# Three of four tiles as float32r products, and degree sums shared two and two between VectorE and GpSimd

## The edit

One tile of each panel moves from `whole` to the float32r products, so that `high` and `low` have three tiles, and one tile's degree sum moves from VectorE to GpSimd. The feature arrays and buffers follow `SPLIT` and `WHOLE` in size, in the setup too.

```diff
-SPLIT, WHOLE = 2, 2
-ON_DVE = 3
+SPLIT, WHOLE = 3, 1
+ON_DVE, ON_POOL = 2, 2
...
-        sums_sb, pool_sums, columns = sb("sums_sb", [T, ON_DVE, GT]), sb("pool_sums", [T, GT]), sb("columns", [T, GT])
+        sums_sb, pool_sums, columns = sb("sums_sb", [T, ON_DVE, GT]), sb("pool_sums", [T, ON_POOL, GT]), sb("columns", [T, GT])
...
                     pool.wait_ge(low_made, n + 1)
-                    part = panel[n % slots][0:T, ON_DVE, :]
+                    part = panel[n % slots][0:T, ON_DVE:CHUNK, :]
...
                 nc.gpsimd.tensor_tensor(columns[:], sums_sb[:, 0, :], sums_sb[:, 1, :], ALU.add).then_inc(columns_step, 1)
                 pool.wait_ge(columns_step, g * 2 + 1)
-                nc.gpsimd.tensor_tensor(columns[:], columns[:], sums_sb[:, 2, :], ALU.add).then_inc(columns_step, 1)
+                nc.gpsimd.tensor_tensor(columns[:], columns[:], pool_sums[:, 0, :], ALU.add).then_inc(columns_step, 1)
                 pool.wait_ge(columns_step, g * 2 + 2)
-                nc.gpsimd.tensor_tensor(columns[:], columns[:], pool_sums[:], ALU.add).then_inc(columns_summed, 1)
+                nc.gpsimd.tensor_tensor(columns[:], columns[:], pool_sums[:, 1, :], ALU.add).then_inc(columns_summed, 1)
```

## The computation

```python
# first layer
h = item_feat @ W_item.T + b_item
b = user_feat @ W_user.T + b_user
return jax.nn.relu(adj @ h + b)
...
# second graph layer: the degrees
d_inv_sqrt = jnp.sum(A_tilde, axis=1) ** (-0.5)
A_norm = d_inv_sqrt[:, None] * A_tilde * d_inv_sqrt[None, :]
```

## Baseline

| what | value |
|---|---|
| three runs | 3328.09, 3331.68, 3310.56 us |
| profiled execution: its time | 3348.61 us |
| profiled execution: span | 3346.8 us |
| TensorE matmul busy | 3160.7 us (94%) |
| VectorE busy | 2720.0 us (81%) |
| ScalarE busy | 1626.9 us (49%) |
| GpSimd busy | 729.0 us (22%) |
| mean granted TensorE clock | 0.963 of full speed |
| read from HBM | 855.57 MB |

### Profiler output for the unedited kernel

The page is one execution under the profiler, slowest core; times in us unless marked ns, Lnnn a source line. Parts: engine busy times, 40 slices in busy tenths (PEclk is TensorE's granted clock), DMA queues, the critical chain, the costliest instruction groups (busy, mean ns, idle before and its releaser), DMA issues. The chain is left out here.

```text
span 3346.8 us, 38965 instructions
## 1 busy us (share of the span) xinstructions
PE 3160.7 (94%) x12977; PEld 2279.0 (68%) x12977; DVE 2720.0 (81%) x3044; ACT 1626.9 (49%) x1826; POOL 729.0 (22%) x586
## 2 busy tenths in 40 slices
PE   6999999999999998799976899999999999989979
PEld 4666666666666665677765788887888878864459
DVE  6999999999999998444777788888888878878871
ACT  2333333333334333455531566766666666656630
POOL 1444444444444444000011000000000000004440
PEclk8999999999999999999985799999999999989979
DMA  7998998998988996000001599999999999973227
GB/s 295 321 318 322 333 324 313 331 326 313 332 325 310 335 325 226 1 1 0 0 1 49 203 366 364 378 365 366 374 371 376 361 358 369 366 262 123 101 99 259
DMA packets 146411, 883.41 MB, mean 264 GB/s; under 512 B 17353, under 2 KB 39241, under 8 KB 145354
## 3 DMA queue, kind: packets, MB, share of 16 engines
q1 hardware_dynamic: 143226, 875.07, 71.0%
q10 hardware_dynamic: 3024, 6.29, 0.5%
HBM read 855.57 MB, written 25.72 MB: 263 GB/s over the span
## 5 line engine op out<-in xcount | busy, mean ns | idle before, releaser
L543 DVE TENSOR_TENSOR low_b<-panel_b,high_b 125x2000 fp32r<-125x2000 f32 x400 | 894.9, 2241 | 192.4 <-ACT high_b L518 179.9
L518 ACT ACTIVATE high_b<-panel_b 125x2000 fp32r<-125x2000 f32 x400 | 751.9, 1880 | 356.9 <-DMA panel_b<-in_adj_t_dram 338.4
L290 PE MATMUL bank<-panel_a,item_whole 125*128 125x500 f32 x1600 | 739.0, 584 | 14.6 <-PEq L178 14.6
L352 ACT ACTIVATE high_a<-panel_a 125x1000 fp32r<-125x1000 f32 x400 | 411.1, 1036 | 551.9 <-PE bank L297 320.8
L426 DVE TENSOR_TENSOR bank<-bank,panel_a 125x1500 f32<-125x1500 f32 x380 | 652.8, 1718 | 0.0
L489 PE MATMUL bank<-high_b,feats_high 125*128 125x500 f32 x1600 | 625.5, 391 | 5.6 <-ACT high_b L518 5.4
L381 POOL TENSOR_TENSOR pool_sums_a<-pool_sums_a,panel_a 125x500 f32<-125x500 f32 x380 | 492.4, 1296 | 629.6 <-DVE low_a L416 624.1
L491 PE MATMUL bank<-high_b,feats_low 125*128 125x500 f32 x1600 | 622.2, 389 | 0.0
L416 DVE TENSOR_TENSOR low_a<-panel_a,high_a 125x1000 fp32r<-125x1000 f32 x400 | 510.3, 1276 | 69.2 <-ACT high_a L352 41.0
L295 PE MATMUL bank<-high_a,item_high 125*128 125x500 f32 x800 | 468.5, 586 | 0.0
L290 PEld LDWEIGHTS bank<-panel_a,item_whole 125*128 125x128 f32 x1600 | 298.6, 190 | 233.1 <-issue 208.3
(11 more groups left out here) (309 smaller groups left out, 2814.0 us busy)
## 6 DMA issues: line engine op xcount, KB each, us to landing
panel_a<-in_adj_t_dram SPq DMA_DIRECT2D x400, 1000.0 KB, 6.4
panel_b<-in_adj_t_dram SPq DMA_DIRECT2D x400, 1000.0 KB, 7.0
slice_weights_dram<-weight_t_o SPq DMA_DIRECT2D x80, 250.0 KB, 2.2
weight_o<-slice_weights_dram SPq DMA_DIRECT2D x20, 1000.0 KB, 7.9
out_dram<-stream ACTq DMA_DIRECT2D x20, 256.0 KB, 6.0
item_t<-in_item_t_dram SPq DMA_DIRECT2D x5, 1000.0 KB, 13.2
stream<-in_x_t_dram SPq DMA_DIRECT2D x4, 1024.0 KB, 28.0
w_in<-in_w_in_t_dram SPq DMA_DIRECT2D x1, 2336.0 KB
```

The source lines that it names most:

```text
L290: t = nc.tensor.matmul(sums_t, whole[:, k * WHOLE + q, :], panel[n % slots][0:T, SPLIT + q, :], start=(k == 0 and q == 0), stop=False, ski ...
L352: nc.scalar.activation(high[n % HIGHS][:], panel[n % slots][0:T, 0:SPLIT, :], ACT.Copy).then_inc(high_made, 1)
L518: nc.scalar.activation(high[n % HIGHS][:], panel[n % slots][0:T], ACT.Copy).then_inc(high_made, 1)
L543: nc.vector.tensor_tensor(low[n % LOWS][:], panel[n % slots][0:T], high[n % HIGHS][:].bitcast(F32), ALU.subtract).then_inc(low_made, 1)
```

## Forecast, written ahead of the run

GpSimd's sum and VectorE's subtraction, in strict turns, bound the first pass: 4.1 us a panel, 84.5 us a group, 1690 us for 20 groups against about 1267. That 420 us more, less a little overlap, gave 3735 us, range 3640 to 3800.

## On the chip

The edit cost 9.3% of the run time.

The changed kernel takes 3647.14 us (median of 4 runs, 3634.29 to 3658.05), the kernel before 3329.89 us (median of 4). The ratio is 1.0933, with a 95% interval of 1.0894 to 1.0972: slower by 9%, or 317 us.

A forecast was written before the change was run, and what follows sets the result against it.

The forecast's parts named there:

- The main cause: First pass: GpSimd's sum and VectorE's subtraction shut each other out, each ending one whole instruction after the other.
- VectorE's work stays the same: First pass, per panel: subtraction rises to about 1716 ns, sum falls from 1718 to about 1194; 2910 before and after.
- Strict turns, one instruction of each a panel: First pass: GpSimd waits for the same panel's subtraction, the next subtraction for GpSimd; 2.4 us can't hide under 1.19.
- The price of a turn: First pass, one panel: 1.06 + 0.52 (500 columns more) + 0.1 (handing over) + 2.4 = 4.1 us.
- handing over: First pass, between VectorE's subtraction and GpSimd's sum: 0.1 us of each panel's 4.1 us.
- All of it on the path: First pass: 20 groups take 1690 us instead of about 1267, and all 420 us more lengthen the kernel.
- overlap at the borders: First pass, borders of the 20-panel groups: overlap there takes a little off the 420 us; no size given.
- TensorE has less to do: First pass: TensorE, which set the pace at 999 of 1000 us busy, gets a little less to do.

## Looking back

### Why the prediction was right in the cause and too high in the sum

The change makes TensorE multiply three of a panel's four tiles as three float32r products instead of two, which lengthens VectorE's subtraction from 1000 to 1500 columns. To make up for it, it moves one tile's degree sum from VectorE to GpSimd. It was forecast slower, at 3735 us with a range of 3640 to 3800; measured were 3647 us against 3330, inside the range at its lower edge. The pass over the matrix was forecast 420 us longer and became 321 us longer. That the total still lies inside the range is in part luck: two errors of opposite sign met, as said below.

**The main cause.** VectorE's subtraction (panel minus its rounded copy, both in SBUF) and GpSimd's sums in SBUF can't run at the same time. Whichever is issued second waits until the other has ended. One turn of both costs 3.78 us, and each panel needs one; before, a panel took 3.15 us. With the changed kernel's second operand replaced by a tile of zeros in PSUM, the kernel took 3287 us; with the same zeros in SBUF it took 3663 us. Size, waits and arithmetic of the two are the same. Of the 9% lost, nothing is left when this exclusion is gone: that kernel is 1.6% below the one before (1.1 to 2.1%). The Trainium skill, SBUF — State Buffer, section "Who interferes with whom", states this as a rule: a VectorE instruction with two SBUF inputs contends with a GpSimd instruction that reads SBUF, and one with at most one SBUF input, outside the 2-port perf modes, does not. The traces agree on both sides: with a PSUM operand the longest of 400 instructions took 1.73 us, with two SBUF operands the median was 2.73 us.

**VectorE's work stays the same: right.** 1.70 us for the subtraction, undisturbed, and 1.20 us for the sum make 2.90; before it was 1.19 + 1.72 = 2.91. What moved was the place. A sum into PSUM has one SBUF operand, so GpSimd can run beside it: in the changed kernel none of these 380 sums took over 1.203 us. Before, GpSimd's 1.26 us fitted under VectorE's 1.72 us sum, but for the groups' borders (a group is 20 panels). After, 2.35 us stand against 1.20 us, and the rest has to be waited for.

**Strict turns, one instruction of each a panel: right in the middle of a group.** There they alternate without a gap: a subtraction ends 1.57 us after the GpSimd sum ahead of it, and that sum's successor 2.21 us after the subtraction.

**The price of a turn: too high by 8%, the step that missed.** The prediction put a panel at 4.1 us, from 1.58 for the subtraction, 2.4 for GpSimd's sum and 0.1 for handing over. Measured were 3.78 in most turns. First, the 2.4 was the time of a sum left alone, and that was nearly right: 2.35 us in the median when nothing holds it up. But a sum that is held up ends 2.21 us after the way is free. The prediction had such a case before it and misread it: a column sum of GpSimd, issued at 754.15 us and lasting 2.11 us, ends 1.13 us after the subtraction that ended at 755.13, and not 1.21 us; left alone it takes 1.25. The Trainium skill, GPSIMD Engine Reference, section "Elementwise — side-by-side cycle accounting", has about 2.6 cycles for each element of such a sum of two tensors; at the 1.2 GHz of its section "Specifications" an estimate by it is 1000 x 2.6 / 1.2 = 2167 ns, 8% below the 2.35 us of the trace. Second, there is mostly no handing over. The prediction let GpSimd wait for the subtraction of the very panel that it sums. The trace has a GpSimd sum issued in the middle of a subtraction, at 729.13 us with the subtraction running until 730.56, so it sums an earlier panel and stands ready. In 46 of 380 sums GpSimd did wait for its own panel's subtraction, as the prediction has it. One of them started 0.08 us after that subtraction's end and took 2.34 us, and its turn cost 4.0 us, close to the 4.1. For a group the usual turns give 20 x 1.57 + 19 x 2.21 + 1.0 for the copy + 3 x 1.13 for the column sums = 77.8 us, where the prediction had 84.5; over 20 groups that is 134 us too much.

**All of it on the path: right, but late panels were left out.** The pass went from 1261.7 to 1583.1 us, 321 more, and the total by 317. With the loads behind the first five panels left out, the pass took 1548.5 us, 77.4 for a group in the mean, close to the sum above. So about 35 us of the 321 come from panels that arrive late. GpSimd works behind and gives the buffers back late, most of all at a group's border, where it has three column sums to make as well: behind one border ScalarE waited 9.16 us for a panel. The prediction took a little off for overlap at the borders; they cost time instead. Without these 35 us the kernel would have taken about 3612 us, an estimate, and that is below the range: this omission hid a part of the price that was too high. ScalarE's 617 us of waiting for panels look like the cause of the loss, and are for the most part its consequence.

**TensorE has less to do: right, but hidden.** Without the exclusion the pass took 1216 us, 45 less than before, with TensorE busy for 990 of 1000 us. In the changed kernel TensorE was busy for only 839 of 1000 us, so none of that showed.

**Neither half would have been good alone.** With only the sums moved the pass took 110 us more: exclusion at a shorter turn, with the subtraction's median at 2.21 us instead of 1.19. With only the third tile changed it took 133 us more: VectorE busy for 992 of 1000 us with its own work. Together they cost 321. To the 110 of the moved sums come 211, and 400 subtractions that are 0.51 us longer in a turn (1.57 instead of 1.06) make 204 of them.

### What to carry to other kernels

Before work moves from VectorE to GpSimd, sort VectorE's instructions by how many SBUF operands they have. Then add up, for one round of the loop, the VectorE instructions with two SBUF operands and GpSimd's instructions. In this kernel the sum cost nothing while it stayed well below the pace that TensorE set, 3.15 us a panel; at 1.57 + 2.21 = 3.78 us it became the pace. In a profile the sign is an instruction whose median stands well above its minimum (1701 and 2731 ns here) while its neighbour with a PSUM operand hardly varies (1191 to 1203 ns); check it by subtracting the end of the other engine's instruction. And before trusting the total of an experiment that leaves out values, see whether a later stage's count of instructions depends on them: read the stage.

### What the runs showed of the hardware that was not expected

- An instruction that was held up needs less time after its release than it takes alone: 1.57 us instead of 1.70 for the subtraction, 2.21 instead of 2.35 (2.29 at the least) for GpSimd's sum. A part of its start seems to be done while it waits; the runs show the difference, not what it consists of.
- The exclusion was the same for two kinds of arithmetic. A multiplication by a broadcast tile of zeros in SBUF had a median of 2728 ns, the subtraction of a full buffer 2731 ns.
